# Layer two of a four-layer cross-attention kernel: queries computed already transposed, two tiles at a time

### What is the reference?

```python
def _L1_xattn_ref(latents, context, Wq, Wk, Wv, Wo):
    ...
    hidden = jnp.concatenate([context, latents], axis=1)
    q = (latents @ Wq.T).reshape(b, q_len, H, HD)
    k = (hidden @ Wk.T).reshape(b, s_len, KV, HD)
    v = (hidden @ Wv.T).reshape(b, s_len, KV, HD)
    ...
    scores = jnp.einsum('bkgqd,bksd->bkgqs', q, k) * scale
    attn = jax.nn.softmax(scores.astype(jnp.float32), axis=-1).astype(q.dtype)
    out = jnp.einsum('bkgqs,bksd->bkgqd', attn, v)
    ...
    return out @ Wo.T
```

### What was edited?

For layer two the weights become the stationary operand and the activations of two tiles (256 columns) the moving one, so queries come out transposed: three chunks of 128 rows for the four heads of 96. The weight columns are reordered on the host: each chunk holds one of heads 0 to 2 and a third of head 3. The 36 matmuls of two tiles are cut in halves: `queries_T_first` in odd steps, `queries_T_rest` in even ones. ScalarE evicts them for both tiles in five copies (`queries_T_out`) into two alternating buffers `qT_two`, which `scores` reads. The query transposes, `q_pair` on both engines and, in this layer, `qT_out` go. Before the loop TensorE computes the queries of tiles 0 and 1 and half of those of tiles 2 and 3, where it computed tiles 0 and 1.

```diff
@@ -202,10 +203,10 @@
         assert o <= w_end
         WQh[5], o = at("f1_hi", [P, KD, F1.cols], F32R, f1_at)
         WQl[5], o = at("f1_lo", [P, KD, F1.cols], F32R, o)
-        q_hat = [None, None]
-        q_hat[0], o = at("q_hat0", [P, HG * dp], F32, work)
-        q_hat[1], o = at("q_hat1", [P, HG * dp], F32, o)
-        assert o <= qkh_at
+        qT_two = [None, None]
+        qT_two[0], o = at("qT_two0", [P, 2, HG * P], F32, work)
+        qT_two[1], o = at("qT_two1", [P, 2, HG * P], F32, o)
+        assert o <= qT_at
         Ks, o = at("k_pair", [P, T + K_RING, 2 * dp], F32, v_at)
         assert o <= sc_at
 
@@ -710,14 +711,38 @@
                            [(st_(HTh, k), st_(HTl, k), WQh[slot][:, k, HG * d:(HG + 4) * d],
                              WQl[slot][:, k, HG * d:(HG + 4) * d]) for k in range(KD)]).then_inc(sem("kv_mm"), 1)
 
-                def transpose_qk_pair(n, m, s):
-
-                    pe.wait_ge(sem("hat"), n + 1)
+                def query_chunk(b, c, ks):
+
+                    t = b % T
+                    out = ps["q"][:, c * 2 * P:(c + 1) * 2 * P] if c < 2 else ps["qT"][:, 0:2 * P]
+                    two = lambda H, k: H[:, k, 2 * t:2 * t + 4, :, 1].rearrange("p b j -> p (b j)")
+                    w = lambda W, k: W[l.slots[b // T % 2]][:, k, c * P:(c + 1) * P]
+                    for k in ks:
+                        pe.matmul(out, w(WQh, k), two(HTh, k), start=(k == 0), stop=False)
+                        pe.matmul(out, w(WQh, k), two(HTl, k), start=False, stop=False)
+                        last = pe.matmul(out, w(WQl, k), two(HTh, k), start=False, stop=(k == KD - 1))
+                    return last
+
+                def queries_T_first(b):
+
+                    if b % T == 0:
+                        pe.wait_ge(sem("w_lo"), b // T * CHUNKS + (l.c0 + KD))
+                    pe.wait_ge(sem("ln_lo"), (phase - 1) * T + b % T + 2)
+                    pe.wait_ge(sem("hat"), l.n0 + b)
+                    pe.wait_ge(sem("qT_ev"), l.n0 + b)
+                    query_chunk(b, 0, range(KD))
+                    query_chunk(b, 1, range(2))
+
+                def queries_T_rest(b):
+                    query_chunk(b, 1, range(2, KD))
+                    if b == 0:
+                        pe.wait_ge(sem("ln_lo"), (phase - 1) * T + 3)
+                    query_chunk(b, 2, range(KD)).then_inc(sem("q_mm"), 2)
+
+                def transpose_k_pair(n, m, s):
+
                     pe.wait_ge(sem("hat_k"), l.n0 + m + 2)
-                    pe.wait_ge(sem("qT_ev"), n)
                     pe.wait_ge(sem("kT_ev"), n)
-                    for h in range(HG):
-                        pe.transpose(ps["qT"][0:d, h * P:(h + 1) * P], q_hat[n % 2][:, h * d:(h + 1) * d], ident[:, :])
                     for j in range(2):
                         last = pe.transpose(ps["kT"][0:d, j * P:(j + 1) * P],
                                             Ks[:, pair_slot(s, K_RING), j * d:(j + 1) * d], ident[:, :])
@@ -752,6 +777,7 @@
                     pe.wait_ge(sem("kT_ev"), n + 1)
                     pe.wait_ge(sem("ssub"), n)
                     
+                    qt = qT if not l.paired else qT_two[(n - l.n0) // 2 % 2][:, (n - l.n0) % 2, :]
                     for hp in range(2):
                         for b in range(NB):
                             c = (hp * NB + b) * l.keys
@@ -759,7 +785,7 @@
                             m = P // heads
                             for r in range(0, P, m):
                                 q = (b * 2 + hp) * P + r
-                                last = pe.matmul(ps["s"][r:r + m, c:c + l.keys], qT[0:d, q:q + m],
+                                last = pe.matmul(ps["s"][r:r + m, c:c + l.keys], qt[0:d, q:q + m],
                                                  kT[0:d, b * l.keys:(b + 1) * l.keys], start=True, stop=True)
                     last.then_inc(sem("s_mm"), 1)
 
@@ -842,16 +868,17 @@
                     pe.wait_ge(sem("ln_lo"), (phase - 1) * T + 1)
                     pair_kv(0, 0, 0, slots[0])
                     norm_T(phase, 3)
-                    queries(n0, 0, slots[0])
+                    queries_T_first(0)
                     norm_T(phase, 4)
                     norm_T(phase, 5)
+                    queries_T_rest(0)
                     pair_kv(1, 0, 1, slots[0])
                     norm_T(phase, 6)
                     norm_T(phase, 7)
-                    transpose_qk_pair(n0, 0, 0)
+                    transpose_k_pair(n0, 0, 0)
                     pe.wait_ge(sem("ln_lo"), (phase - 1) * T + 2)
                     pair_kv(2, 1, 0, slots[0])
-                    queries(n0 + 1, 1, slots[0])
+                    queries_T_first(2)
                     pe.wait_ge(sem("ln_lo"), phase * T)
                     scores(n0)
                     pair_kv(3, 1, 1, slots[0])
@@ -899,9 +926,11 @@
                             m = p * 2 * T + kv_event(u)
                             if u < T:
                                 pair_kv(m, u, 0, slots[0])
-                            queries(n + 2, u % T, slots[u // T])
+                            b = i * 2 * T + s + 2 + s % 2
+                            if b < l.steps:
+                                (queries_T_first if s % 2 else queries_T_rest)(b)
                             v = (s + 1) % (2 * T)
-                            transpose_qk_pair(n + 1, (i + (s + 1) // (2 * T)) * 2 * T + kv_event(v), v)
+                            transpose_k_pair(n + 1, (i + (s + 1) // (2 * T)) * 2 * T + kv_event(v), v)
                             if u < T:
                                 pair_kv(m + 1, u, 1, slots[0])
                             transpose_p(n)
@@ -932,7 +961,7 @@
                                 norm_T(phase + 1, 0)
                                 norm_T(phase + 1, 1)
                                 if l.paired:
-                                    transpose_qk_pair(n + 1, i * 2 * T + kv_event(s + 1), s + 1)
+                                    transpose_k_pair(n + 1, i * 2 * T + kv_event(s + 1), s + 1)
                                 else:
                                     transpose_qk(n + 1)
                             project_out(n - 1, s - 1 - T, slots[1], i * 2 + 1, spare=0 if s == 2 * T - 2 else 10)
@@ -1150,11 +1179,18 @@
                         act.wait_ge(sem("q_mm"), n + 1)
                         act.activation(sq[:, 0:HG * d], q_bank(l, n)[:, 0:HG * d], ACT.Square).then_inc(sem("squared"), 1)
 
-                def q_pair(n):
-
-                    act.wait_ge(sem("q_mm"), n + 1)
-                    act.wait_ge(sem("qkT_mm"), n - 1)
-                    copy(q_hat[n % 2][:, :], ps["q"][:, 0:HG * d]).then_inc(sem("hat"), 1)
+                def queries_T_out(b):
+
+                    act.wait_ge(sem("q_mm"), l.n0 + b + 2)
+                    act.wait_ge(sem("s_mm"), l.n0 + b - 2)
+                    by_q = qT_two[b // 2 % 2][:, :, :].rearrange("p t (b h q) -> p h (t b) q", b=NB, h=HG)
+                    from_q = lambda v: v.rearrange("p (c b q) -> p c b q", b=2 * NB, q=S)
+                    copy(by_q[0:d, 0:2], from_q(ps["q"][0:d, :]))
+                    for c in range(2):
+                        last = copy(by_q[c * 32:(c + 1) * 32, 3], from_q(ps["q"][d:P, :])[:, c])
+                    last.then_inc(sem("hat"), 2)
+                    copy(by_q[0:d, 2], from_q(ps["qT"][0:d, 0:2 * P])[:, 0])
+                    copy(by_q[64:96, 3], from_q(ps["qT"][d:P, 0:2 * P])[:, 0]).then_inc(sem("qT_ev"), 2)
 
                 def v_pair(n, m, t, j):
 
@@ -1214,14 +1250,16 @@
                 norm_hi(phase, 5)
                 norm_x(phase, 7)
                 if l.paired:
+                    queries_T_out(0)
                     v_pair(n0, 1, 0, 1)
                 norm_hi(phase, 6)
                 if not l.paired:
                     v_and_squares(n0 + 1, 1)
                 norm_hi(phase, 7)
-                qT_out(n0)
                 if l.paired:
                     v_pair(n0 + 1, 2, 1, 0)
+                else:
+                    qT_out(n0)
                 last_i = l.groups // 2 - 1
                 for i in range(0, l.groups // 2):
                     for s in range(2 * T):
@@ -1240,8 +1278,6 @@
                         if l.paired:
                             if kv_too:
                                 v_pair(n + 2, p * 2 * T + kv_event(u), u, 0)
-                            elif u >= T:
-                                q_pair(n + 2)
                             if s == 2 * T - 2 and i > last_i - 1:
                                 norm_hi(phase + 1, 0)
                                 norm_hi(phase + 1, 1)
@@ -1254,14 +1290,18 @@
                                     norm_hi(phase + 1, 1)
                         else:
                             v_and_squares(n + 2, (s + 2) % 4)
-                        if s == 2 * T - 1:
-                            if i < last_i:
+                        b = i * 2 * T + s + 2
```

(25 more changed lines are left out.)

### What does the profiler show before the change?

How to read it: one execution, slowest core, us unless ns; L and a number is a source line. 1 busy time by engine, 2 the same in 40 slices (tenths; PEclk the granted TensorE clock), 3 DMA queues, 4 the chain that set the end, 5 groups by cost and what they waited for, 6 DMA issues and landing times.

```text
span 1984.8 us, 32000 instructions
## 1 busy us (share of the span) xinstructions
PE 1920.8 (97%) x12000; PEld 1592.8 (80%) x12000; DVE 1401.6 (71%) x2804; ACT 764.5 (39%) x1599; POOL 593.1 (30%) x389
## 2 busy tenths in 40 slices
PE   8798899999989999999999998999999999999999
PEld 2133798998768888888888887899999898999987
DVE  7998667767766666666666767767666676667685
ACT  2242534534454333334334343333343433333333
POOL 5897301101043233223223223222232222222222
PEclk9999999999999999999999999999999999999999
DMA  5103101100021011011011001010010101000001
GB/s 151 40 0 59 46 20 30 33 19 9 1 75 46 25 38 46 25 38 46 25 38 45 21 23 53 22 33 28 27 38 25 38 25 38 25 30 28 27 1 43
DMA packets 29767, 68.54 MB, mean 35 GB/s; under 512 B 6192, under 2 KB 8368, under 8 KB 29616
## 3 DMA queue, kind: packets, MB, share of 16 engines
q1 hardware_dynamic: 28944, 65.71, 11.2%
q10 hardware_dynamic: 672, 0.79, 0.2%
HBM read 60.13 MB, written 2.10 MB: 31 GB/s over the span
## 4 chain that ended last, share of the span: by engine, by line
PE 84%; DVE 7%; POOL 4%; issue 4%; ACT 1%; DMA 0%; DVEq 0%; POOLq 0%; ACTq 0%
PE ps_y L439 7%; PE ps_y L441 7%; PE ps_q L441 7%; PE ps_y L440 7%; PE ps_q L439 7%; PE ps_q L440 7%; PE ps_kv L439 6%; PE ps_s L762 6%; PE ps_kv L441 6%; PE ps_kv L440 6%; POOL pv_prod L1440 3%; PE ps_qT L743 3%; PE ps_pT L775 2%; PE ps_oT L799 2%; PE ps_oT L439 1%
## 5 line engine op out<-in xcount | busy, mean ns | idle before, releaser
L1382 POOL TENSOR_TENSOR rnorm<-meansq,mhalf 128x5 f32<-128x5 f32 (+1 forms) x128 | 159.4, 1245 | 936.3 <-DVE meansq L1793 936.3
L1789 DVE TENSOR_REDUCE sumsq<-squares 128x5 f32<-128x640 f32 (+1 forms) x128 | 113.5, 887 | 270.2 <-ACT squares L1151 270.2
L980 ACT ACTIVATE oT_hi<-ps_oT 32x128 fp32r<-32x128 f32 (+3 forms) x256 | 104.2, 407 | 407.2 <-PE ps_oT L441 238.3
L439 PE MATMUL ps_kv<-wqkv_hi,hT_hi 128*128 128x256 f32 x756 | 220.6, 292 | 0.5 <-DVE hT_lo L1512 0.3
L439 PE MATMUL ps_y<-wo_hi,oT_hi 128*128 128x512 f32 x512 | 212.5, 415 | 1.5 <-DVE oT_lo L1512 1.5
L441 PE MATMUL ps_kv<-wqkv_hi,hT_lo 128*128 128x256 f32 x756 | 213.9, 283 | 0.0
L440 PE MATMUL ps_kv<-wqkv_lo,hT_hi 128*128 128x256 f32 x756 | 213.7, 283 | 0.0
L441 PE MATMUL ps_y<-wo_hi,oT_lo 128*128 128x512 f32 x512 | 202.8, 396 | 0.0
L440 PE MATMUL ps_y<-wo_lo,oT_hi 128*128 128x512 f32 x512 | 202.3, 395 | 0.0
L439 PE MATMUL ps_q<-wqkv_hi,hT_hi 128*128 128x512 f32 x504 | 199.9, 397 | 0.0
L441 PE MATMUL ps_q<-wqkv_hi,hT_lo 128*128 128x512 f32 x504 | 199.7, 396 | 0.0
(11 more groups left out here) (417 smaller groups left out, 4761.2 us busy)
## 6 DMA issues: line engine op xcount, KB each, us to landing
stage<-in_l_qkv SPq DMA_DIRECT2D x72, 384.0 KB, 3.0
stage<-in_l_o SPq DMA_DIRECT2D x36, 512.0 KB, 3.6
v_by_head<-v_padded SPq DMA_DIRECT2D x32, 66.0 KB, 2.8
ctxn<-in_ctx SPq DMA_DIRECT2D x8, 256.0 KB, 5.0
x<-in_x SPq DMA_DIRECT2D x4, 512.0 KB, 7.6
ctxT<-in_ctxT SPq DMA_DIRECT2D x1, 2048.0 KB, 7.9
out_x<-x SPq DMA_DIRECT2D x8, 256.0 KB, 2.0
o_l<-o_by_head SPq DMA_DIRECT2D x24, 64.0 KB, 2.4
```

Source lines behind the costliest of these rows:

```text
L439: pe.matmul(out, sh, mh, start=(k == 0), stop=False)
L980: return act.activation(out, in_, ACT.Copy)
L1382: pool.tensor_tensor(rs[:, 0:k], ms[:, 0:k], mhalf[:, 0:k], ALU.pow).then_inc(sem("rnorm"), 1)
L1789: dve.tensor_reduce(ss[:, 0:nq], sq[:, 0:nq * d].rearrange("p (h c) -> p h c", h=nq), AX.X, ALU.add)\
```

### How fast was the old version?

| | |
|---|---|
| median of 3 runs | 1986.6 us (1986.24 to 1987.1) |
| profiled execution, its own time | 1986.63 us |
| its span in the profile | 1984.8 us |
| TensorE busy | 1920.8 us, 97% |
| TensorE weight loads (overlap) | 1592.8 us, 80% |
| VectorE busy | 1401.6 us, 71% |
| ScalarE busy | 764.5 us, 39% |
| GpSimd busy | 593.1 us, 30% |
| mean granted TensorE clock | 0.995 |

### Did it help?

Slower: a run takes 2.8% more time than it did.

The changed kernel took 2044.55 us (median of 4 runs, 2039.47 to 2046.57) against 1986.42 us before, a ratio of 1.028 (95% interval 1.0268 to 1.0293): 58 us slower, 2.8%. Its profiled execution spans 2040.7 us.

A forecast was written before the change was run, and what follows sets the result against it. TensorE was taken to bound layer two's steps with keys, a VectorE loop with TensorE those without; 6.0 + 1.6 - 2.1 = 5.5 us gained, from 1986.6 to 1981.1 us, range 1977.5 to 1986.5.

The forecast's parts named there:

- the same 4.32 us: TensorE, layer two: queries of two tiles, 24 matmuls of 384 columns or 36 of 256, were to take 4.32 us either way.
- the doubled spacing: Query matmuls: reading every second element might space them 0.24 us, not 0.12; 576 matmuls cost 69 us more, about 2050 us.
- the case slower as a whole: Whole kernel: the outcome that the change makes it slower, given a chance of 0.09.
- The gain of 5.5 us: Whole kernel: 6.0 + 1.6 - 2.1 us, from 1986.6 to 1981.1 us.
- The 14 steps with keys: TensorE-bound steps of layer two: four query transposes fewer were to save 0.43 us each, 6.0 us.
- The steps without keys: Among the 16 other steps, credited 0.1 us each, 1.6 us; VectorE's key eviction still stands behind its own chain.
- the milder way to the other side: ScalarE's five query copies might delay the exponentials of VectorE's loop; no size or separate chance given.
- The queries of a third tile ahead of the first scores: Before the first scores, queries of three tiles instead of two: 18 matmuls of 0.12 us, a cost of 2.1 us.

### Why was the prediction wrong?

**The main cause.** The changed kernel is 58 us slower (2044.55 us against 1986.42 us) because its query matmuls read their moving operand at every second float32r element, and each then takes 0.23 us instead of 0.12 us. With the same matmuls reading 256 neighbours, and nothing else altered, the kernel took 1.0007 times the time of the kernel before (0.9993 to 1.0022), instead of 1.028 times. The clock did not do it: from 260 to 300 us the granted clock was 1.00 in the traces of all three.

**The step that failed.** The prediction held that the queries of two tiles cost the same 4.32 us as 24 matmuls of 384 columns and as 36 of 256, since the columns are the same. The 36 took 8.3 us, at 0.23 us each. The 0.12 us for 256 columns came from the matmuls of probabilities and values, whose moving operand is made of neighbours; it was carried over to an operand with another access. The prediction did name the doubled spacing, with about 2050 us, as the strongest way to the other side, but gave the case slower as a whole a chance of 0.09. The trace before could not settle it: there the alternating activations were the stationary operand. Read so, the step costs nothing visible. In this timeline of TensorE before the change, the first two matmuls have stationary neighbours (keys and values of one batch), the last two have every second element (queries), and all start 0.17 to 0.18 us apart:

```profile
283.01 0.33 PE L440 MATMUL ps_kv<-l_even_qkv_lo,hT_hi 128*128 128x384 f32 x1
283.18 0.34 PE L441 MATMUL ps_kv<-l_even_qkv_hi,hT_lo 128*128 128x384 f32 x1
283.36 0.34 PE L439 MATMUL ps_q<-l_even_qkv_hi,hT_hi 128*128 128x384 f32 x1
283.53 0.34 PE L440 MATMUL ps_q<-l_even_qkv_lo,hT_hi 128*128 128x384 f32 x1
```

**Where the time came in.** Layer two by stretches, from the end of the filling matmuls ahead of it (the identity by itself, to keep TensorE busy) to its last exponentials, in us, each from the start times of the exponentials in the three traces:

| stretch | before | changed | changed, neighbours read |
|---|---|---|---|
| to the first exponentials | 19.69 | 27.46 | 21.59 |
| 14 steps with keys | 154.44 | 177.33 | 149.36 |
| 14 steps without keys | 99.94 | 116.81 | 100.44 |
| the passage from without to with | 9.17 | 13.13 | 10.18 |
| the last two | 19.06 | 20.02 | 19.79 |
| sum | 302.30 | 354.75 | 301.36 |

The last column against the one beside it is the price of reading every second element: 53.4 us of the 56.3 us between the two spans (2040.7 and 1984.4). 576 matmuls at 0.11 us would be 63 us. The price shows in full where TensorE sets the pace: 28.0 us in the steps with keys, which is 14 times 18 matmuls at 0.11 us, and 5.9 us ahead of the first exponentials, for 54 matmuls. In the steps without keys, with as many matmuls as those with keys, it is only 16.4 us; there TensorE first used up the time that it had waited for VectorE (from 340 to 370 us it is busy 27.68 us with neighbours read, 29.88 us as changed). Of the 2.9 us left, 0.7 us lie ahead of layer two, where both kernels do the same work, and 2.2 us behind it, where the changed kernel's granted clock is 0.91 in two windows of 20 us (from 600 and from 640 us) and the other's 1.00. What ties that to the step is not shown; the kernel before has such a window too, 0.91 from 560 to 580 us.

**The gain of 5.5 us.** With neighbours read, the other steps of the prediction can be seen by themselves. Of the predicted 5.5 us, 0.9 us are there at the end of layer two, too little to be told from nothing in the time of the whole kernel.

- The 14 steps with keys were to gain 0.43 us each, 6.0 us: they gained 0.36 us each, 5.1 us (11.03 to 10.67 us on average). The mechanism, four transposes less in steps that TensorE bounds, was right. The missing 0.07 us are in the queries: the 18 matmuls of a step take 2.15 us with neighbours read, from the first start to that of the next work, where the 12 of 384 columns took 2.08 us. At 0.18 and 0.12 us, rounded, the prediction could not see that.
- The steps without keys were to gain 0.1 us each: they gained nothing (99.94 and 100.44 us). The scores no longer wait for queries but still follow VectorE's key eviction. The timeline of one such step, VectorE's output remainder, its key eviction, and TensorE's scores behind them:

```profile
344.97 1.45 DVE L1552 TENSOR_TENSOR oT_lo<-ps_oT,oT_hi 96x384 fp32r<-96x384 f32 x4
346.45 0.42 DVE L1870 COPY kT<-ps_kT 96x256 f32<-96x256 f32 x1
346.97 1.13 PE L788 MATMUL ps_s<-kT,qT_two 96*128 96x128 f32 x8 [0.20 <-issue]
```

  Some of the 0.5 us that they lost is what the prediction had named as the milder way to the other side, ScalarE's copies delaying the exponentials. In two of the 14 steps ScalarE's cut of the next weights stood behind its five query copies, and the exponentials behind the cut: they started 0.22 and 0.21 us after the end of VectorE's subtraction, where before it was 0.04 us at most in all 14. That accounts for 0.35 us, read from the trace. ScalarE in the first of the two, where the subtraction ended at 349.56 us:

```profile
348.23 0.77 ACT L1009 ACTIVATE qT_two<-ps_qT 96x256 f32<-96x256 f32 x2
349.03 0.85 ACT L1009 ACTIVATE l_even_qkv_hi<-stage 128x768 fp32r<-128x768 f32 x1
349.78 0.61 ACT L1210 ACTIVATE scores<-scores 128x512 f32<-128x512 f32 x1
```

- The queries of a third tile ahead of the first scores were to cost 2.1 us: 1.9 us.
- Not foreseen: the passage to the next pair of groups lost 1.0 us. The first half of its queries now comes one step earlier than the keys that used to be first in need of the new weights, and ScalarE's cut of those weights (it writes their high part) stands behind its query copies. The timeline with neighbours read, ScalarE's last query copy and its cut, GpSimd's low part of the weights, TensorE's wait of 1.36 us for it:

```profile
362.83 0.38 ACT L1009 ACTIVATE qT_two<-ps_qT 32x256 f32<-32x256 f32 x1
...
363.23 0.84 ACT L1009 ACTIVATE l_even_qkv_hi<-stage 128x768 fp32r<-128x768 f32 x1
...
364.16 1.82 POOL L1377 TENSOR_TENSOR l_even_qkv_lo<-stage,l_even_qkv_hi 128x768 fp32r<-128x768 f32 x1 [7.64 <-ACT l_even_qkv_hi L1009]
...
366.03 0.39 PE L721 MATMUL ps_q<-hT_hi,l_even_qkv_hi 128*128 128x256 f32 x1 [1.36 <-POOL l_even_qkv_lo L1377]
```

- Not foreseen either: the last two steps lost 0.7 us. With no queries left to compute there, TensorE waited 2.10 us for the probabilities, and the scores behind that wait took 1.98 us for 1.13 us; the mean granted clock from 510 to 535 us was 0.93, part of it thus at 1.2 instead of 2.4 GHz, where before it was 1.00. The kernel that reads blocks of 64 shows the same: a wait of 2.10 us, scores of 1.94 us, a clock of 0.93. With neighbours read:

```profile
513.40 0.66 PE L801 MATMUL ps_pT<-ident,scores 128*128 128x128 f32 x4 [2.10 <-DVE scores L1899]
...
515.26 1.98 PE L788 MATMUL ps_s<-kT,qT_two 96*128 96x128 f32 x8 [0.74 <-issue]
```

The two unforeseen losses and the queries ahead, 1.0, 0.7 and 1.9 us, and 0.5 us in the steps without keys, take back 4.1 of the 5.1 us. That the wait and the clock account for the 1.0 and the 0.7 us is read from the trace; no kernel without them was run.

### What carries over to other kernels?

When operands change sides, the time of a matmul is taken from a row whose moving operand has the same access, not only the same width; where there is no such row, the range has to hold both cases. A layout that alternates two kinds of elements can be free for the stationary operand and halve the rate of the moving one, as it did here, so it decides which side the operand can take. And work moved a step earlier also needs its inputs a step earlier: follow their producers, here the cut of the next weights, back through their queues.

### What did the runs show of the hardware?

A float32r matmul with 256 moving columns repeated every 0.12 us with a moving operand of neighbours or of blocks of 64 neighbours, and every 0.23 us with every second element, every fourth element, or pairs with two left out, all at a granted clock of 1.00. The slower rate is one and the same for the three, and it does not come from the span of the read: blocks of 64 lie across 448 elements, pairs across 510. Where between 2 and 64 neighbours in a row the rate changes was not tried.

The Trainium skill, SBUF — State Buffer, section "Door 1: The DMA port swizzle", says of SBUF's 16-byte lines that two hits on a line keep the full rate and that a step is free up to four float32 elements. The traces here differ: every second element and pairs both hit each 16-byte line twice, yet took 0.23 us in place of 0.12 us, and every fourth element took 0.23 us too. For the moving operand of a float32r matmul the measurement decides.
